# A graph network's boundary between two adjacency layers: counts a tile ahead, flag summed by TensorE, operand split by VectorE alone

**Profiler page.** How to read it: one execution, slowest core, us unless ns; L and a number is a source line. 1 busy time by engine, 2 the same in 40 slices (tenths; PEclk the granted TensorE clock), 3 DMA queues, 4 the chain that set the end, 5 groups by cost and what they waited for, 6 DMA issues and landing times.

```text
span 2362.3 us, 43419 instructions
## 1 busy us (share of the span) xinstructions
PE 2289.5 (97%) x14308; PEld 2018.1 (85%) x14308; DVE 1667.4 (71%) x3244; ACT 870.1 (37%) x1169; POOL 413.5 (18%) x526
## 2 busy tenths in 40 slices
PE   7999998999999999999999999989999899999998
PEld 5999998999987777777778888878888788878887
DVE  5766666888876666666667656667777777777777
ACT  5444444777740000000003444453444444444333
POOL 5011111444310000000000222212221122212222
PEclk9999998999999999999999999999999999999999
DMA  3444442555410000000102444445554455536663
GB/s 133 143 141 134 140 144 75 172 163 166 161 57 11 17 18 10 18 9 18 67 0 73 156 162 164 153 142 170 165 170 161 145 168 173 168 124 210 200 203 125
DMA packets 55421, 285.38 MB, mean 121 GB/s; under 512 B 6416, under 2 KB 13104, under 8 KB 55216
## 3 DMA queue, kind: packets, MB, share of 16 engines
q1 hardware_dynamic: 48944, 278.62, 35.6%
q10 hardware_dynamic: 6400, 5.90, 0.8%
HBM read 281.08 MB, written 3.41 MB: 120 GB/s over the span
## 4 chain that ended last, share of the span: by engine, by line
PE 92%; DVE 4%; issue 1%; DMA 1%; ACT 1%; POOL 1%; ACTq 0%; DVEq 0%; SPq 0%; POOLq 0%
PE bank L1252 31%; PE bank L1284 25%; PE bank L1291 20%; PE bank L1279 7%; PE bank L1280 7%; PE bank L1329 1%; DVE H L949 1%; PE bank L1310 1%; DVE LO L833 1%; PE bank L1490 0%; DMA SHIFT<-in_be 0%; DVE ACC L1119 0%; DMA X<-in_x 0%; POOL H L448 0%; POOL VE L459 0%
## 5 line engine op out<-in xcount | busy, mean ns | idle before, releaser
L1284 PE MATMUL bank<-H,HI 128*128 128x512 f32 x2704 | 678.1, 400 | 16.7 <-DVE H L949 11.3
L1284 PEld LDWEIGHTS bank<-H,HI 128*128 128x128 f32 x2704 | 498.5, 190 | 126.2 <-issue 16.0
L1291 PE MATMUL bank<-H,LO 128*128 128x256 f32 (+1 forms) x4056 | 545.9, 285 | 1.2 <-DVE LO L833 1.1
L1252 PE MATMUL bank<-EHI,H 128*128 128x512 f32 x1664 | 525.7, 395 | 16.3 <-DVE ACC L1119 16.0
L1291 PEld LDWEIGHTS bank<-H,LO 128*128 128x128 f32 x4056 | 514.8, 189 | 15.4 <-DVE LO L833 2.6
L1119 DVE SCALAR_TENSOR_TENSOR ACC<-bank,NODE,ACC 128x256 f32<-128x256 f32 x806 | 353.0, 479 | 198.9 <-PE bank L1252 191.0
L459 POOL TENSOR_TENSOR VE<-MV,EPSC 128x1 f32 (+1 forms) x156 | 152.9, 980 | 1876.7 <-DVE MV L877 1876.7
L1252 PEld LDWEIGHTS bank<-EHI,H 128*128 128x128 f32 x1664 | 312.6, 188 | 95.7 <-DVE ACC L1119 21.0
L1279 PE MATMUL bank<-H,HI 128*128 128x258 f32 (+1 forms) x1352 | 336.5, 289 | 7.0 <-DVE H L953 2.8
L504 ACT ACTIVATE HI<-RAW 128x1664 fp32r<-128x1664 f32 x156 | 248.6, 1594 | 254.9 <-PE bank L1284 166.9
L1280 PE MATMUL bank<-H,HI 128*128 128x256 f32 x1352 | 329.0, 283 | 0.0
(11 more groups left out here) (154 smaller groups left out, 2331.4 us busy)
## 6 DMA issues: line engine op xcount, KB each, us to landing
RAW<-in_adjb SPq DMA_DIRECT2D x156, 832.0 KB, 4.4
RAWX<-in_adjb SPq DMA_DIRECT2D x52, 832.0 KB, 4.4
RAWY<-in_adjb SPq DMA_DIRECT2D x52, 832.0 KB, 4.5
RAWZ<-in_adjb SPq DMA_DIRECT2D x52, 832.0 KB, 4.4
EW<-in_e_w SPq DMA_DIRECT2D x16, 512.0 KB, 3.5
out<-X ACTq DMA_DIRECT2D x26, 128.0 KB, 1.8
X<-in_x SPq DMA_DIRECT2D x1, 2560.0 KB, 13.7
X<-in_x SPq DMA_DIRECT2D x1, 768.0 KB, 8.1
```

Source lines behind the costliest of these rows:

```text
L1252: mm = nc.tensor.matmul(psum, lhs(l, a), rhs(r, a), start=a == 0 and i == 0, stop=a == C - 1 and i == 2)
L1284: mm = nc.tensor.matmul(pacc[s][:, :], lhs, both, start=begin, stop=end and j == HB - 1)
L1291: mm = nc.tensor.matmul(pacc[s][:, 0:w], LO[:, q, j * P:(j + 1) * P], H[:, q * HB + j, 0:w], start=False, stop=False, skip_group_check=True)
```

**Timings so far.**

| what | value |
|---|---|
| median of 3 runs | 2364.89 us (2364.72 to 2365.01) |
| the profiled execution, its own time | 2364.46 us |
| its span in the trace | 2362.3 us |
| TensorE busy | 2289.5 us, 97% |
| VectorE, ScalarE, GpSimd busy | 1667.4, 870.1, 413.5 us |
| granted TensorE clock, mean | 0.989 |
| TensorE's share of the chain that ended last | 92% |

**Reference program.**

```python
h = relu(_layernorm(x));  x = x + ((adj @ (h @ neigh_W.T)) / (adj.sum(1) + 1) | h) @ lin_W.T     # layer 0
h = relu(_layernorm(x))                                                                          # layer 1
filt = tanh(adj * adj) * (adj > 0)
vals, idx = top_k(filt, 700);  new_adj = the entries of filt in each row's top 700, others 0
x = x + relu(new_adj @ (tanh(h @ W_proj + b_proj) @ W_gcn) + b_gcn)
```

**Patch.** The counts of tile t+1 are taken by TensorE in tile t, ahead of the last 13 matmuls of that tile, and those of tile 0 ahead of tile 0's first matmul. VectorE compares the counts with 700, and one matmul with ones (`over_sum`, after two blocks of the last tile) sums the comparisons over the partitions, in place of GpSimd's reduction. The seven low parts that GpSimd made are VectorE's. The first tile of layer 1 has an order of its own on TensorE (`first_tile`), and the queues of ScalarE and VectorE at the boundary are reordered.

```diff
         def by_pool(p):
-            return list(range(7)) if p == LAYER1 else []
+            return []
...  GpSimd
-                        pool.wait_ge(cmax_done, 1)
-                        nc.gpsimd.partition_all_reduce(CALL[:, :], CMAX[:, :], P, bass.bass_isa.ReduceOp.max).then_inc(
-                            call_done, 1)
-                        for j in by_pool(LAYER1):
-                            ...
...  ScalarE, into_layer1
-                    dense_2(LAYER0, prev.prev())
                     row(LAYER0, prev)
                     general()
-                    cut_some(LAYER1, 0, len(by_pool(LAYER1)))
+                    turned(LAYER0, prev)
                     squashed(LAYER1, first, 0)
-                    turned(LAYER0, prev)
+                    dense_2(LAYER0, prev.prev())
                     hi(LAYER1, first, 0)
-                    cut_some(LAYER1, len(by_pool(LAYER1)), HB)
+                    cut_some(LAYER1, 0, HB)
+                    squashed(LAYER1, first, 1)
                     dense_1(LAYER0, prev)
-                    squashed(LAYER1, first, 1)
                     hi(LAYER1, first, 1)
-                    cut_some(LAYER1, HB, HB + 6)
+                    cut_some(LAYER1, HB, HB + 3)
                     row(LAYER0, LAST)
+                    cut_some(LAYER1, HB + 3, HB + 6)
+                    turned(LAYER0, LAST)
                     dense_2(LAYER0, prev)
-                    cut_some(LAYER1, HB + 6, HB + 8)
-                    turned(LAYER0, LAST)
-                    cut_some(LAYER1, HB + 8, T - 1)
+                    cut_some(LAYER1, HB + 6, T - 1)
                     dense_1(LAYER0, LAST)
+                    squashed(LAYER1, first.next(), 0)
                     dense_2(LAYER0, LAST)
                     cut_some(LAYER1, T - 1, T)
...  VectorE, the flag
-                dve.wait_ge(cnt_kept, T)
-                nc.vector.tensor_reduce(CMAX[:, :], CNT[:, :], AX.X, ALU.max).then_inc(cmax_done, 1)
+                dve.wait_ge(over_summed, 1)
+                nc.vector.tensor_reduce(CALL[0:1, :], pflag[0:1, 0:T], AX.X, ALU.max).then_inc(call_done, 1)
                 dve.wait_ge(call_done, 1)
-                nc.vector.tensor_scalar(FLAG[:, :], CALL[:, :], float(TOP), None, ALU.is_gt).then_inc(flag_done, 1)
+                nc.vector.tensor_scalar(FLAG[0:1, :], CALL[0:1, :], 0.0, None, ALU.is_gt).then_inc(flag_done, 1)
...  VectorE, into_layer1
+                    counted(LAYER0, LAST)
+                    dve.wait_ge(cnt_kept, T)
+                    nc.vector.tensor_scalar(OVER[:, :], CNT[:, :], float(TOP), None, ALU.is_gt).then_inc(over_ready, 1)
                     sums(LAYER0, prev)
-                    counted(LAYER0, LAST)
                     general()
                     squared(LAYER1, first, 0)
                     squared(LAYER1, first, 1)
                     turned(LAYER0, prev)
                     lo(LAYER1, first, 0)
-                    cut_some(LAYER1, 0, HB)
+                    cut_some(LAYER1, 0, 4)
+                    sums(LAYER0, LAST)
+                    cut_some(LAYER1, 4, HB)
                     dense(LAYER0, prev)
-                    sums(LAYER0, LAST)
-                    cut_some(LAYER1, HB, HB + 6)
+                    lo(LAYER1, first, 1)
+                    cut_some(LAYER1, HB, HB + 3)
                     turned(LAYER0, LAST)
-                    cut_some(LAYER1, HB + 6, T - 1)
-                    lo(LAYER1, first, 1)
+                    cut_some(LAYER1, HB + 3, T - 2)
+                    squared(LAYER1, first.next(), 0)
                     dense(LAYER0, LAST)
-                    squared(LAYER1, first.next(), 0)
-                    cut_some(LAYER1, T - 1, T)
+                    cut_some(LAYER1, T - 2, T)
...  VectorE, step: counted(p, k) moves from the end of a tile to behind sums(p, k.prev())
...  TensorE
+            def over_sum():
+                pe.wait_ge(over_ready, 1)
+                nc.tensor.matmul(pflag[0:2, 0:T], ONEB[:, :], OVER[:, :], start=True, stop=True).then_inc(over_summed, 1)
...
+                    k = Tile(0, 0)          # first_tile; high_high, high_low: the two products of a high part
+                    high_high(0, 0, HB)
+                    part(LAYER1, k, 0, True)
+                    dense_b(LAYER0, LAST.prev())
+                    high_low(0, 0, HB)
+                    turn(LAYER0, LAST)
+                    high_high(1, 0, HB - 2)
+                    dense_a(LAYER0, LAST)
+                    part(LAYER1, k, 1, True, blocks=(0, HB - 2))
+                    high_low(1, 0, HB - 2)
+                    bias_row(LAYER1, k)
+                    dense_b(LAYER0, LAST)
+                    high_high(1, HB - 2, HB)
+                    high_low(1, HB - 2, HB)
+                    part(LAYER1, k, 1, True, blocks=(HB - 2, HB))
...  TensorE, step
-                    part(p, k, 0, False)
+                    if p == LAYER1 and not beyond(k.t):
+                        first_tile()
+                        return
+                    if p == LAYER0 and not beyond(k.t):
+                        count(p, k)
+                    into_layer1 = p == LAYER0 and k is LAST
+                    part(p, k, 0, False, {2: over_sum} if into_layer1 else {})
                     part(p, k, 0, True)
-                    count(p, k)
+                    if into_layer1:
+                        turn(p, k.prev())
...
                     part(p, k, 1, False)
+                    if p == LAYER0 and k.before(T - 1):
+                        count(p, k.next())
                     part(p, k, 1, True)
                     if into_layer1:
                         general()
-                        turn(p, k.prev())
                         dense_a(p, k.prev())
```

More of the change, by code:

```diff
@@ L158, in build @@
         SUM2 = sb("SUM2", [P, F])
-        CMAX = sb("CMAX", [P, 1])
+        OVER = sb("OVER", [P, T], BF16)
         CALL = sb("CALL", [P, 1])
@@ L201, in build @@
         pnode = bank[6]
+        pflag = bank[7]
         pturn = bank[4:6]
@@ L230, in build @@
         pick_set, brow_hi, brow_ready = sem("pick_set"), sem("brow_hi"), sem("brow_ready")
-        cmax_done, call_done, flag_done, bits_set = sem("cmax_done"), sem("call_done"), sem("flag_done"), sem("bits_set")
+        over_ready, over_summed, call_done, flag_done, bits_set = (
+            sem("over_ready"), sem("over_summed"), sem("call_done"), sem("flag_done"), sem("bits_set"))
         frow_in, fsq_done, fval_done, fbit_done, fkeep_done, fturned, fout_ready, fout_done, frow_again = (
@@ L439, in norm @@
                     n = T * p + k.t
-                    if p == LAYER0 and k is LAST:
-                        pool.wait_ge(cmax_done, 1)
-                        nc.gpsimd.partition_all_reduce(CALL[:, :], CMAX[:, :], P, bass.bass_isa.ReduceOp.max).then_inc(
-                            call_done, 1)
-                        for j in by_pool(LAYER1):
-                            pool.wait_ge(split_hi, j + 1)
-                            nc.gpsimd.tensor_tensor(lo_of(j), HN[:, j, :], hi_of(j).bitcast(F32), ALU.subtract).then_inc(
-                                split_lo_pool, 1)
                     if p == LAYER1 and isinstance(k.t, int) and k.t == 1:
@@ L756, in step @@
                     if p == LAYER1:
-                        squashed(p, k.next(), 0)
                         if old:
+                            squashed(p, k.next(), 0)
                             row(p, k.prev())
@@ L1198, in step @@
                         sums(p, k.prev())
+                    counted(p, k)
                     if p == LAYER2 or ((p in L3 or p == LAYER1) and old):
@@ L1222, in step @@
                         weights_lo(p)
-                    counted(p, k)
                 tiles(dve, step)
@@ L1306, in count @@
                 if p == LAYER0:
+                    if beyond(k.t - 1):
+                        pe.wait_ge(cnt_kept, k.t - 1)
                     for q in range(2):
@@ L1444, in _, with first_tile, high_high, high_low @@
                         group(2 * g + 1, 1)
+                def first_tile():
+                    n = 2 * T * LAYER1
+                    def high_high(q, j0, j1):
+                        pe.wait_ge(hi_ready, n + q + 1)
+                        for j in range(j0, j1):
+                            pe.wait_ge(split_hi, q * HB + j + 1)
+                            nc.tensor.matmul(pacc[0][:, 0:F], HI[:, q, j * P:(j + 1) * P], hi_of(q * HB + j),
+                                             start=q == 0 and j == 0, stop=False)
+                    def high_low(q, j0, j1):
+                        for j in range(j0, j1):
+                            pe.wait_ge(split_lo, q * HB + j + 1)
+                            mm = nc.tensor.matmul(pacc[0][:, 0:F], HI[:, q, j * P:(j + 1) * P], lo_of(q * HB + j),
+                                                  start=False, stop=q == 1 and j == HB - 1)
+                        if j1 == HB:
```

(16 more changed lines are left out.)

**Predicted.** TensorE was taken to bound the kernel except at the handover from layer 0 to layer 1. From 2364.9 us, less 13.6 gained there, plus 5.7 at the start, came 2357 us, range 2352 to 2361.

**Outcome.** The edit hardly moved the run time (-0.36%).

The changed kernel takes 2356.51 us (median of 7 runs, 2355.22 to 2358.01) against 2364.89 us (7 runs, 2364.49 to 2365.83): a ratio of 0.9964, with a 95% interval from 0.9952 to 0.9976, or 8.4 us less. The profiled execution took 2355.82 us.

A forecast was written before the change was run, and what follows sets the result against it.

The forecast's parts named there:

- What bounds the kernel: Whole kernel: TensorE bounds it, except at the handover from layer 0 to layer 1, where its matmuls run dry near 384.8 us.
- The flag near 378 us: Last tile of layer 0: the flag comes near 378 instead of 384.6 us; ScalarE and VectorE start some 6 us earlier.
- The new waits: TensorE waits about 1.6 us for the last tile's comparison, 1.4 at its branch, some 2 for VectorE in the first tile.
- A gain of 12.3 us up to tile 1, and 1.3 us by the clock behind it: Boundary: layer 1's tile 1 starts near 406.3 instead of 418.6 us; 1.3 us more where the clock need not be low.
- GpSimd's parts taken off the path: Boundary: GpSimd, busy in all of 392 to 398 us on seven low parts, leaves the path; no size of its own.
- A price of 3.2 us at the start and 2.5 us for the clock: Layer 0's tile 0: counts ahead of the first matmul delay it 3.2 us; a pause may lower the clock, 2.5 us more.
- Nothing in the steady tiles: Steady tiles: the mask is ready over a microsecond before TensorE asks for it, so nothing is counted there.
- The way to the other side: Start's clock low 6 us more, clock drops in new first tile, boundary gives only 6: about 2367 us; chance of slower 0.05.
- the two terms: The gain at the boundary and the clock behind it, 13.6 us, and the price at the start, 5.7 us.

**Why the prediction was right.**

(The boundary, here, is the time from the first wide matmul of layer 0's last tile to the first matmul of layer 1's tile 1.) The main cause of the gain is the early flag: the engines learn 7.9 us ahead of the last tile's end that no row has more than 700 positive entries, and prepare the next layer under the old layer's matmuls. With everything as changed but the flag late the kernel took 2364.43 us, no better than before; with the flag alone moved up in the kernel before it took 2358.1 us, and the boundary shrank from 44.8 to 36.2 us; the whole change makes it 32.6 us. Of these 12.15 us, 0.65 are counts that only moved to the start; of the other 11.5, the flag makes 7.9 to 8.9 and the new orders with the split 2.6 to 3.6.

- **What bounds the kernel.** The forecast said TensorE everywhere but at the boundary, where the flag comes too late and the clock falls. The traces fit it: TensorE is busy for 97% of both spans, the counts a tile ahead cost nothing in the steady tiles of layer 0, and the stretch behind the boundary did not move (1943.7 and 1943.8 us).
- **The flag near 378 us.** It came at 381.74. The last tile starts 3.7 us later than before, so on the old time line that is 378.0: right. VectorE's first squares start 6.35 us earlier on that line (383.37 where it was 386.00), against some 6 forecast.
- **The new waits.** Forecast were 1.6 us for the comparison, 1.4 us at TensorE's branch and some 2 us for VectorE in the first tile. Measured: 1.38 us, none, and 2.67 us. The branch cost nothing because the flag had long been there: TensorE's queue reads it at 387.5, with matmuls in flight until 389.6. The 1.3 us of before were for a flag that had only just come.
- **A gain of 12.3 us up to tile 1, and 1.3 us by the clock behind it.** The walk was good: on the old time line tile 1 starts at 406.5, against 406.3 forecast, which is 12.15 us. But 0.65 us of these are the last tile's counts, which the start now pays; the forecast took them off its price there and, it seems, not off its gain. Without them the gain is 11.5 us. Tile 1 does run faster, 4.69 us to its bias row in place of 6.00, which is the forecast's 1.3 us; but a wait of 1.34 us for ScalarE's row follows, because VectorE squares the next rows before it sums the first tile, and takes it back. The same order stood before, when the slower tile 1 hid it. The term was 13.6 us and came to 11.5: 1.3 us for this wait, 0.65 for the counts. The rows of tile 1's bias and of that wait:

```profile
414.87 0.28 PE L1296 MATMUL bank<-BROW,PICK 128*128 128x256 f32 x1
416.49 0.44 PE L1331 MATMUL bank<-IDN,ROW 128*128 128x128 f32 x2 [1.34 <-ACT ROW L521]
```

- **GpSimd's parts taken off the path.** The forecast named this as a part of the gain without a price of its own. It has next to none once the flag is early: with the seven parts back on GpSimd the kernel took 2356.35 us, the same, and the boundary 32.9 us. Where both engines split, each makes a part every 0.88 us; alone, VectorE takes 0.35 us for one and GpSimd 0.70 (4.92 us for seven, in the kernel with the flag alone). So in 0.88 us the two make two parts, where VectorE by itself makes two and a half. The Trainium skill, page "SBUF — State Buffer", section "SBUF: two separate sides", says that of a VectorE instruction with two operands from SBUF and a GpSimd instruction that reads SBUF, the one that starts first has the port pair that they share for the whole instruction, and the other waits. The trace agrees: a GpSimd part that began while VectorE was in a subtraction of two SBUF operands of 1.89 us took 2.14 us and ended 0.6 us behind that subtraction, and where both split they start in turn.
- **A price of 3.2 us at the start and 2.5 us for the clock.** The direction was right, and so was the delay: TensorE waits 4.45 us for tile 0's masks where it had waited 1.31 us, and its first wide matmul comes 3.3 us later, the counts' own time taken off. The clock falls to 0.50, as feared, but only until 74.8 us, and with about 1.2 us it costs half of the 2.5. Together 4.5 us, 1.2 less than forecast. With no count ahead in tile 0 the kernel took 2351.86 us, 4.65 us less, which is that price to the run's own spread, and its clock stays at 1.00 there. With only tile 0's own counts put back it took 2357.0 us, for then tile 1's counts wait 1.94 us for a mask in tile 0, and the clock falls there.
- **Nothing in the steady tiles.** Right: without the pause, the stretch of layer 0 (306.3 us) is that of before (305.7) and the counts that were moved into it (0.65).
- **The way to the other side.** It asked for a clock held low 6 us longer at the start and low again in the first tile. Neither came: the first tile is granted 1.00, in spite of a wait of 2.67 us.

The sum of the two terms is 4.5 - 11.5 = -7.0 us, against -7.9 forecast and -8.4 measured. Of the rest, 1.4 us lie ahead of layer 0, where the change alters nothing, 1.0 of them in the first loads (VectorE has the first rows of `X` at 9.33 us in place of 10.35). With the kernel before run once more, layer 0 started 0.5 us earlier and the stretch behind the boundary was 2.3 us longer, so differences of that size come and go; whether all of the 1.4 us does stays open. That the median met the forecast to half a microsecond is in part luck: the gain was put 2.1 us too high, the price 1.2 us too high, which partly cancel, and the 1.4 us ahead of layer 0 were in no term.

Not tried: which of the new orders makes the 2.6 to 3.6 us that the boundary gains beside the flag; a part of the 3.6 may be the clock, which falls behind TensorE's wait in the last tile with the flag alone and not with the whole change. Nor was it tried how much of the flag's lead comes from the counts taken a tile ahead and how much from the sum on TensorE. Before, VectorE had the last counts at 379.56 us and then waited 4.81 us for GpSimd's reduction. In the changed kernel the flag comes 2.4 us behind the last count (379.38 and 381.74). With that in place of the reduction alone, by an estimate from these rows, the flag would have come near 381.9, some 2.9 us ahead of the tile's end (384.84) in place of 7.9.

**What to carry to other kernels.**

A decision that all engines read belongs under the work before it: ask in the trace when its inputs are complete, not when its consumers are, and shift its producer a tile ahead if need be. But a producer shifted ahead needs its own inputs earlier too, above all at the first tile, where nothing has run up a lead: here that cost 4.5 us. Start the lead one tile later, and the price goes while the gain stays. And handing half of VectorE's job to GpSimd is to be measured with both at work: here it saved next to nothing.

**What the runs showed of the hardware.**

- The same pause does not always cost the clock. In five traces TensorE waits 1.38 or 1.39 us for the comparison at the same place. In the changed kernel the windows around it are granted 1.00 and 1.00, and the same holds with GpSimd's parts put back and with the counts ahead from tile 1 on. In the kernel with tile 0's counts put back, and in the one with the flag alone, the clock falls behind that wait (windows of the first, then of the second):

```profile
376.00:382.00 6.00, 4.62 (x29) 4.39 (x29) 3.88 (x15) 1.55 (x4) 0.94 (x3) 0.77 0.43 142
382.00:388.00 6.00, 6.00 (x50) 6.00 (x50) 4.12 (x3) 2.33 (x5) 0.00 (x0) 0.94 0.01 4
```

```profile
376.00:382.00 6.00, 4.62 (x36) 4.39 (x36) 3.83 (x11) 2.22 (x4) 0.00 (x0) 0.93 0.41 128
382.00:388.00 6.00, 6.00 (x43) 6.00 (x42) 4.16 (x8) 0.43 (x2) 0.93 (x3) 0.78 0.20 84
```

  The first of them takes 34.1 us for the boundary where the changed kernel takes 32.6, with the same program there. A wait of this length is a chance of some 1.5 us more, not a sure price. Nor does the longer pause always cost more: the wait of 2.46 to 2.67 us in the first tile of layer 1 left the clock at 1.00 in all four traces that have it (the changed kernel, and those with tile 0's counts put back, with GpSimd's parts put back and with the counts ahead from tile 1 on).
- A branch on a flag in a register stopped VectorE for 1.63 us behind the flag (1.26 us in the kernel before), but TensorE, which it stopped for 1.33 us before, not at all once the flag was known while matmuls were in flight.
